# An audio tower on one core: VectorE's forward scan moved from step 0 to the end of step 1

## The diff under test

The entry of `extras` that holds the forward scan (with `x_ends` ahead of it) moves from after the second maximum of step 0 to after the fourth maximum of step 1, the last thing that VectorE does in that step. Nothing else differs.

```diff
             extras = {
-                (0, 1): [(scan, 0, EMBED)],
+                (1, 3): [(scan, 0, EMBED)],
                 (3, 0): [(scan, 1, EMBED)],
                 (5, 0): [(largest_head, 0, OUTPUT)],
```

## The computation

```
h = (ewma_forward(x) + ewma_backward(x)) / 2 @ W.T + b        # 128 -> 256 channels, alpha = 0.1
n = layernorm(h)
q, k, v = bitlinear(n)       # rmsnorm, int8 rounding of the rows, ternary weights
a = softmax(q k / 4) v       # 16 query heads, 8 key heads, 16 wide
h = h + bitlinear(layernorm(a) * g + b)
h = h + down(silu(gate(layernorm(h))) * up(layernorm(h)))     # inner width 1024, ternary weights
```

## The kernel as it stood

| | before |
|---|---|
| median of 3 runs | 1639.75 us (1639.65 to 1640.73) |
| profiled execution, its time / its span | 1643.22 / 1641.4 us |
| TensorE (PE) busy | 1489.7 us (91%) |
| VectorE (DVE) busy | 1401.3 us (85%) |
| ScalarE (ACT) busy | 1363.4 us (83%) |
| GpSimd (POOL) busy | 1196.1 us (73%) |
| forward scans (L708) | 32 of 999 ns |
| backward scans (L711) | 32 of 1099 ns |

### One profiled run, no edit

One profiled execution on the slowest core, in us unless ns is written; L12 is line 12 of the kernel. 1 busy time (PEld: TensorE's weight loads), 2 busy tenths in 40 slices (PEclk: granted clock), 3 DMA queues, 4 the chain that ended last, 5 costly groups with the idle time before them and its releaser, 6 DMA issues.

```text
span 1641.4 us, 39159 instructions
## 1 busy us (share of the span) xinstructions
PE 1489.7 (91%) x10468; PEld 859.4 (52%) x10468; DVE 1401.3 (85%) x3402; ACT 1363.4 (83%) x2693; POOL 1196.1 (73%) x2062
## 2 busy tenths in 40 slices
PE   3699999999999999999999999999996888988986
PEld 1345555555555555555555555555542666666664
DVE  5878998888888888888888888988863899999996
ACT  2368898888888888888888888888886788888886
POOL 3556777777777777777777777777645788889885
PEclk9999999999999999999999999999997999999998
DMA  4433334333433343333333333333320011111111
GB/s 143 139 107 101 94 108 110 91 105 105 113 94 92 105 112 91 105 105 105 103 91 105 98 106 91 109 101 111 88 77 1 20 37 31 35 37 31 34 37 39
DMA packets 115155, 139.70 MB, mean 85 GB/s; under 512 B 8586, under 2 KB 101479, under 8 KB 114596
## 3 DMA queue, kind: packets, MB, share of 16 engines
q1 hardware_dynamic: 113508, 134.43, 29.2%
q10 hardware_dynamic: 1600, 4.72, 0.8%
HBM read 68.81 MB, written 70.31 MB: 85 GB/s over the span
## 4 chain that ended last, share of the span: by engine, by line
PE 50%; POOL 20%; issue 11%; DVE 8%; ACT 3%; POOLq 2%; DMA 1%; DVEq 0%; SPq 0%; ACTq 0%
PE maxima_ps L442 13%; PE heads_ps L475 11%; PE scores_ps L459 10%; PE work_ps L373 5%; PE scores_ps L1263 4%; POOL qkv_tokens L1509 3%; DVE maxima L694 3%; POOL probs L1459 2%; PE work_ps L392 2%; PE work_ps L382 2%; POOL h_centred L1004 2%; DVE resid L746 2%; PE work_ps L1281 2%; POOL shift_rest L966 1%; POOL channels L1477 1%
## 5 line engine op out<-in xcount | busy, mean ns | idle before, releaser
L694 DVE TENSOR_REDUCE maxima<-maxima_ps 125x1 f32<-125x375 f32 x1536 | 798.7, 542 | 93.8 <-PE maxima_ps L442 80.0
L531 ACT ACTIVATE probs<-scores_ps 125x750 f32<-125x750 f32 x768 | 592.8, 796 | 94.6 <-PE scores_ps L459 90.9
L442 PE MATMUL maxima_ps<-stacks 96*125 96x375 bf16 x1536 | 537.6, 356 | 32.3 <-DVE maxima L694 24.2
L442 PEld LDWEIGHTS maxima_ps<-stacks 96*125 96x125 bf16 x1536 | 206.2, 136 | 375.1 <-DVE maxima L694 235.2
L459 PE MATMUL scores_ps<-stacks 99*125 99x375 bf16 x1536 | 376.3, 326 | 5.0 <-ACT probs L531 3.1
L475 PE MATMUL heads_ps<-probs,values 125*32 125x375 f32 x3072 | 323.4, 493 | 0.8 <-ACT probs L531 0.8
L459 PEld LDWEIGHTS scores_ps<-stacks 99*125 99x125 bf16 x1536 | 208.4, 138 | 43.8 <-ACT probs L531 9.8
L1391 DVE SCALAR_TENSOR_TENSOR stacks<-scores_ps,f_gate_up_scale,probs 125x512 f32<-125x512 f32 x192 | 136.1, 747 | 12.0 <-ACT probs L1325 10.3
L1325 ACT ACTIVATE probs<-scores_ps,f_gate_up_scale 125x512 f32<-125x512 f32 x192 | 131.4, 685 | 13.7 <-PE scores_ps L1263 9.9
L1459 POOL TENSOR_SCALAR probs<-stacks,f_product_small 125x1024 f32<-125x1024 f32 x96 | 107.1, 1116 | 20.6 <-DVE f_product_small L1408 12.5
L1399 DVE TENSOR_REDUCE f_product_amax<-stacks 125x1 f32<-125x1024 f32 x96 | 116.2, 1211 | 2.3
(11 more groups left out here) (129 smaller groups left out, 2707.2 us busy)
## 6 DMA issues: line engine op xcount, KB each, us to landing
stacks<-q_scratch SPq DMA_DIRECT2D x64, 562.5 KB, 4.6
q_scratch<-parts SPq DMA_DIRECT2D x64, 281.2 KB, 3.0
stacks<-k_scratch SPq DMA_DIRECT2D x64, 281.2 KB, 5.2
q_scratch<-parts SPq DMA_DIRECT2D x64, 187.5 KB, 3.6
out<-qkv_tokens SPq DMA_DIRECT2D x32, 375.0 KB
k_scratch<-parts SPq DMA_DIRECT2D x32, 281.2 KB, 3.1
x_sb<-x SPq DMA_DIRECT2D x32, 187.5 KB, 4.6
k_scratch<-parts SPq DMA_DIRECT2D x32, 187.5 KB, 3.6
```

The source lines that it names most:

```text
L442: nc.tensor.matmul(maxima_ps[0:P, u % 2, 0:T], q_stack[parity][0:ROWS, head, tile_cols(t)], k_stack[parity][0:ROWS, head // 2, :], start=T ...
L531: nc.scalar.activation(probs[:, n % TILES, 2 * k:2 * k + 2, :], scores_ps[0:P, k, :, 0:T], ACT.Exp, scale=float(D) ** -0.5).then_inc(probs ...
L694: nc.vector.tensor_reduce(maxima[:, t, head:head + 1], maxima_ps[0:P, u % 2, 0:T], axis=AX.X, op=ALU.max)\
```

## Expected

VectorE's emptying of back1, for which TensorE's back2 waits, was taken to bound the new place. 28 iterations times 1.1 us, or 31 us, on 1639.75 us gave about 1670 us; 8 times in 10 between 1656 and 1676 us.

## Timing with the edit

The kernel now needs 5.7% more time.

| | before | after |
|---|---|---|
| median | 1639.73 us (4 runs) | 1731.85 us (4 runs, 1728.81 to 1738.99) |
| ratio to before, 95% interval | | 1.0567 (1.0531 to 1.0602) |
| profiled execution, its time / its span | 1643.22 / 1641.4 us | 1728.81 / 1727.0 us |
| mean granted TensorE clock | 0.989 | 0.960 |
| TensorE busy | 1489.7 us (91%) | 1521.6 us (88%) |

The account below looks back on a forecast made before the run.

Parts of the forecast that it names:

- TensorE's order ties its next turn of the heads (back2) to VectorE's emptying of the shared bank before it (back1), and nothing further on takes the delay back: Steps 1 and 2: back1 emptied 1.16 us later delays back2 and later slots, 1.1 us in each of 28 iterations.
- The moved work takes 1.16 us there, as it did at the old place: End of step 1, after the fourth maximum: x_ends and scan delay the emptying of back1 by 1.16 us.
- Taking the scan away from its old place only lengthens VectorE's idle time: Step 0 into step 1: GpSimd's split does not wait for the scan, so removal only adds 1.16 us VectorE idle.

## Afterwards

### Why the prediction was wrong

The main cause: at its new place the moved work runs beside a long GpSimd instruction and waits for it. The two-column `x_ends` and the forward scan together hold VectorE for 2.69 us per iteration instead of 1.16 us, directly ahead of the work for which TensorE waits; and after the longer idle time TensorE's granted clock often falls. In an iteration at full clock the 1.16 us of the forecast and the 1.53 us of the meeting, less 0.67 us that came back where the scan had stood, make 2.02 us; 2.05 us were measured (38.64 us on average, against 36.59 us before). Of the 85 us that the profiled execution grew, this makes 27 times 2.05 us, or 55 us; the iterations at a lower clock make the other 30 us (27 times 1.10 us, the mean iteration of 39.74 us against 38.64 us).

- *TensorE's order ties its next turn of the heads (back2) to VectorE's emptying of the shared bank before it (back1), and nothing further on takes the delay back.* This held. With two plain maxima of 0.90 us added on VectorE at the new place, and the scan left where it was, an iteration grew by 0.9 us at full clock and the kernel from 1641.4 to 1666.4 us.

- *The moved work takes 1.16 us there, as it did at the old place.* This is the step that failed. `x_ends` took 1.35 to 1.65 us in the steady state instead of 0.16 to 0.21 us, because GpSimd's bias addition of 1.81 us was running, and the scan 1.29 us instead of 1.00. With `x_ends` left at its old place and the scan alone moved, the scan took the wait over (2.21 us, 1727.3 us in all). With the bias addition moved two places back in GpSimd's program, `x_ends` fell to a median of 0.25 us and the time to 1693.0 us, while the same edit without the move of the scan changed nothing (ratio 0.9992). So it is the meeting of the two engines, not VectorE's order, that makes the extra. The Trainium skill, "SBUF — State Buffer", section "Who interferes with whom", says that VectorE and GpSimd share a pair of SBUF ports: a VectorE instruction with two SBUF inputs contends with a GpSimd instruction that reads SBUF, so does one in a two-port mode, which a `tensor_scalar` can enter, and whichever issues first keeps the pair for its whole instruction. That `x_ends` ran in such a mode no trace shows. The traces agree on who is slowed: the scan (two SBUF tensors) and `x_ends` (a `tensor_scalar`) are, and a maximum over one SBUF tensor, beside the same addition, took 0.98 us for two and slowed nothing. They agree on the end of `x_ends`, 0.02 us after the addition. The scan, moved alone, ended 0.80 us after the addition though it takes 1.00 us alone, so about 0.2 us of it did overlap.

- *Taking the scan away from its old place only lengthens VectorE's idle time.* This was wrong as well, in the other direction. There the scan held a small GpSimd step, 0.90 us instead of 0.23, in the chain for which TensorE's first transposes of step 1 (shift1) waited 0.80 us; over the whole run their waits for this chain fell from 21.9 to 2.0 us. The move gave about 0.67 us per iteration back, which hid part of the loss; this share is read from the traces, and no run measured it apart.

- *The clock.* The forecast has no term for TensorE's clock, which was 1.00 through the steady part. In the changed kernel TensorE idles 2.44 to 2.75 us ahead of back2, and 17 of 27 iterations have a mean granted clock of 0.96 or 0.92; in the one read closely it falls to 0.50 after this wait, at 767 to 769 us. These iterations take 39.95 to 41.27 us, against 38.64 us on average for the other ten. With an idle time of 0.76 us (the two added maxima) no iteration of 27 shows a fall; with 1.57 to 1.69 us (bias addition later) 17 do, and with 1.97 to 2.19 us (scan alone moved) 18, more of them at 0.92 than in the changed kernel (ten against five). So the longer idle time did not always cost more clock. That the idle time is what lowers the clock is inferred from this order and these counts. Why an iteration with the same idle time keeps its clock, as the one at 723 us did after 2.53 us, these runs do not settle.

Both meetings of the engines could be seen in the trace of before, though not the falls of the clock: GpSimd's step of 24 columns took 0.90 us beside the scan and 0.23 us elsewhere, and the bias addition stood at 716.65 to 718.46 us, just where the scan was to start at 716.83 us.

### What to carry to other kernels

A duration read at one place need not hold at another where other neighbours run: here 0.16 us became 1.44 us. Before VectorE work that reads two SBUF tensors, as this scan does, or is a `tensor_scalar` on SBUF, as `x_ends` is, is moved, look at what GpSimd runs at both places: a long GpSimd instruction at the new one can be added to it, and a GpSimd instruction that grew beside it at the old one (0.90 us for 0.23 us here) comes back. And where the wait falls on TensorE, allow for falls of its clock on top of the wait itself: here about 1.1 us per iteration on top of 2.05 us.

### What the runs showed that was not expected

- The wait for the other engine stands in the trace as duration, not as idle time: `x_ends`, on two columns, reads as 1.44 us busy on VectorE. A busy share that grows with an unchanged instruction count (1401 to 1451 us for 3402 instructions) is the sign to look for.
- It works in both directions, and passes on: beside the scan GpSimd's multiplication took 1.34 us instead of 0.73 in the changed kernel, its scaling 1.20 instead of 0.59 with the scan alone moved, and its bias addition 2.44 instead of 1.81 with that addition placed later.
- Four kernels (the changed one, the scan alone moved, the bias addition later, the two added maxima) fit one sum to 0.16 us per iteration in the full-clock stretches read, so the mechanism leaves little over; the falls of the clock, about 1.1 us per iteration in the changed kernel, vary from one iteration to the next.
- A shorter wait need not show in the time: with the scan alone moved, an iteration at full clock was 0.57 us shorter than in the changed kernel, but more falls of the clock left the whole only about 5 us quicker (1727.3 against 1731.9 us).
